# Adding a graph kernel's old rows to a block's sum by an identity matmul on TensorE, with ScalarE copying the bank back

## The diff under test

In the five chunks ahead of the last, the block's old rows enter the sum in PSUM by one more matmul, with the identity matrix as weights, that closes the accumulation. ScalarE then copies the bank over the block's rows, ahead of its copy of the block's next indices, and counts `acc_added`; VectorE's add is gone there, and it builds the next `hot` only. In the last chunk VectorE adds as before. TensorE's hardware loop over groups 1 to 3 becomes three copies of its body; ScalarE's loop starts one group earlier, with the copies in it; VectorE waits for ScalarE's copies once, behind the last of these chunks.

```diff
--- before.py
+++ after.py
@@ -549,6 +549,17 @@
                         act.activation(xr[:, u, :], xT[:, bass.ds(g * UN + u, 1), :], ACT.Copy
                                        ).then_inc(S["xr_ready"], 1)
 
+            def summed(s, g, us=range(UN)):
+                for u in us:
+                    act.wait_ge(S["agg_done"], (g + s * NG) * UN + (UN + u + 1))
+                    act.activation(acc[:, bass.ds(g * UN + u, 1), :], b(AG[u])[:, 0:D], ACT.Copy
+                                   ).then_inc(S["acc_added"], 1)
+
+            def sum_and_index(s, g):
+                for u in range(UN):
+                    summed(s, g, (u,))
+                    index_group(s, g + 1, (u,))
+
             def keep_carried(s):
 
                 act.wait_ge(S["sort_done"], s + 1)
@@ -567,8 +578,9 @@
                 keep_carried(s)
                 next_records(s + 1)
                 index_group(s, 0, range(2, UN))
-                with act.Fori(1, NG) as g:
-                    index_group(s, g)
+                with act.Fori(0, NG - 1) as g:
+                    sum_and_index(s, g)
+                summed(s, NG - 1)
 
             def more(s, k):
                 act.wait_ge(R["table_ready"], k + 1)
@@ -756,7 +768,7 @@
             def sort_chunk_piece(s, g):
                 sort_piece(S, g + s * NG, g * PIECES[s] + sum(WIDE[:s]), PIECES[s], SPAN[s])
 
-            def aggregate(Q, n, u, tiles, fetched_tiles, own=None):
+            def aggregate(Q, n, u, tiles, fetched_tiles, own=None, onto=None):
                 pe.wait_ge(Q["acc_added"], n * UN + used(AG, u))
                 if own is not None:
 
@@ -771,7 +783,9 @@
                 for j in range(tiles):
                     last = pe.matmul(b(AG[u])[:, 0:D], lhsT=hot[:, u * NJ + j, :],
                                      rhs=fetched[:, u * NJ + j, :],
-                                     start=(j == 0 and own is None), stop=(j == tiles - 1))
+                                     start=(j == 0 and own is None), stop=(j == tiles - 1 and onto is None))
+                if onto is not None:
+                    last = pe.matmul(b(AG[u])[:, 0:D], lhsT=ident[:, :], rhs=acc[:, onto, :], start=False, stop=True)
                 last.then_inc(Q["agg_done"], 1)
 
             def sum_group(s, g, us=range(UN), last=False):
@@ -780,7 +794,8 @@
                     tiles = TAIL[s] if last and u == UN - 1 else POP[s]
                     ahead = (NG * sum(POP[:s]) if u < UN - 1 else (NG - 1) * sum(POP[:s]) + sum(TAIL[:s]))
                     aggregate(S, g + s * NG, u, tiles, g * POP[s] + (ahead + tiles),
-                              own=g + (s * NG + 1) if u == s else None)
+                              own=g + (s * NG + 1) if u == s else None,
+                              onto=g * UN + u if s < SC - 1 else None)
 
             project(0)
             base(0)
@@ -819,7 +834,7 @@
                 pe.wait_ge(S["table_ready"], s + 1)
                 open_sort(s + 1)
                 sort_chunk_piece(s + 1, 0)
-                with pe.Fori(1, NG - 1) as g:
+                for g in range(1, NG - 1):
                     sum_group(s, g)
                     sort_chunk_piece(s + 1, g)
                 sort_chunk_piece(s + 1, NG - 1)
@@ -1064,10 +1079,9 @@
             def hot_block(s, g, u):
                 weighted_hot(S, TAB[s] + g * (UN * POP[s]), g + s * NG, u, POP[s])
 
-            def add_and_next(s, g, us=range(UN), last=False):
+            def next_hot(s, g, us=range(UN), last=False):
 
                 for u in us:
-                    add_block(S, g + s * NG, g, u)
                     if last:
                         hot_block(s + 1, 0, u)
                     else:
@@ -1163,19 +1177,20 @@
 
                 block_hot(s + 1, blk_const)
                 running_count(run_const, CC)
-                add_and_next(s, 0, range(0, 2))
+                next_hot(s, 0, range(0, 2))
                 place_count(s + 1)
                 top(s + 1)
-                add_and_next(s, 0, range(2, UN))
+                next_hot(s, 0, range(2, UN))
                 dve.wait_ge(S["rec_ready"], s + 1)
                 build_chunk_piece(s + 1, 0)
                 keep_top(s + 1)
                 with dve.Fori(1, NG - 1) as g:
                     build_chunk_piece(s + 1, g)
-                    add_and_next(s, g)
+                    next_hot(s, g)
                 build_chunk_piece(s + 1, NG - 1)
                 take_table(S, TAB[s + 1], POP[s + 1], s + 1)
-                add_and_next(s, NG - 1, last=True)
+                next_hot(s, NG - 1, last=True)
+            dve.wait_ge(S["acc_added"], (SC - 1) * NG * UN + UN)
             dve.drain()
             dve.sem_inc(S["calm"], 1)
```

## The computation

```python
def gnn(x, edge_row, edge_col, edge_val, weight_l, bias_l, weight_r, bias_r):
    h = x @ weight_l
    msgs = edge_val[:, None] * h[edge_col]
    agg = segment_sum(msgs, edge_row, num_segments=3125)
    return agg + bias_l + x @ weight_r + bias_r

x = x + gnn(layernorm(x), src, dst, edge_weight, ...)
x = x + ffn(layernorm(x)[None], ...)[0]   # top-1 of 8 experts, 256 -> 1024 -> 256, with a capacity
```

## The kernel as it stood

| | before |
|---|---|
| median of 3 runs | 899.2 us (897.76 to 900.45) |
| the profiled execution: time / span | 899.83 us / 898.1 us |
| TensorE matmul busy | 694.9 us (77%) |
| TensorE weight load busy | 582.8 us (65%) |
| VectorE busy | 672.8 us (75%) |
| ScalarE busy | 231.2 us (26%) |
| GpSimd busy | 522.5 us (58%) |

### Its profile

How to read it: one execution, slowest core, us unless ns; L and a number is a source line. 1 busy time by engine, 2 the same in 40 slices (tenths; PEclk the granted TensorE clock), 3 DMA queues, 4 the chain that set the end, 5 groups by cost and what they waited for, 6 DMA issues and landing times.

```text
span 898.1 us, 15064 instructions
## 1 busy us (share of the span) xinstructions
PE 694.9 (77%) x4538; PEld 582.8 (65%) x4538; DVE 672.8 (75%) x1768; ACT 231.2 (26%) x527; POOL 522.5 (58%) x537
## 2 busy tenths in 40 slices
PE   0796688768677977788758786778763999999992
PEld 0584567557556765566647665657652999999992
DVE  5979988898689968996898975477754676666652
ACT  3441000100010101000000001223231677777750
POOL 5003565777777777777777777777714044444422
PEclk9997699679988989698989996687865999999997
DMA  7112222333333333333333336555523444545400
GB/s 196 59 61 71 77 87 84 100 100 104 104 101 102 106 105 101 103 95 103 104 106 106 103 104 199 164 164 163 160 85 100 126 118 116 136 117 124 114 10 9
DMA packets 52043, 96.28 MB, mean 107 GB/s; under 512 B 10312, under 2 KB 34840, under 8 KB 51992
## 3 DMA queue, kind: packets, MB, share of 16 engines
q0 software_dynamic: 27136, 64.67, 26.2%
q1 hardware_dynamic: 24568, 30.71, 10.8%
q10 hardware_dynamic: 288, 0.26, 0.1%
HBM read 83.06 MB, written 13.76 MB: 108 GB/s over the span
## 4 chain that ended last, share of the span: by engine, by line
PE 48%; DVE 28%; issue 10%; DVEq 4%; DMA 4%; POOL 4%; ACT 1%; ACTq 0%; POOLq 0%; SPq 0%
PE bank L772 14%; PE ps_sort L752 7%; PE bank L905 7%; PE bank L907 7%; PE bank L906 7%; DVE late L1032 6%; DVE early L1059 4%; DVE late L296 3%; POOL landed L441 3%; DMA landed<-h_rows,idx 2%; DVE rank L1016 2%; DVE nodes L1078 2%; PE bank L718 2%; DVE steps L986 1%; PE bank L765 1%
## 5 line engine op out<-in xcount | busy, mean ns | idle before, releaser
L441 POOL DMA_INDIRECT landed<-h_rows,idx x440 | 423.3, 962 | 212.4 <-issue 120.1
L772 PE MATMUL bank<-landed,early 128*128 128x256 f32 x880 | 256.8, 444 | 77.5 <-issue 44.2
L772 PEld LDWEIGHTS bank<-landed,early 128*128 128x128 f32 x880 | 183.5, 219 | 130.8 <-issue 61.7
L542 ACT ACTIVATE idx<-t_dst 128x3 uint32 (+4 forms) x150 | 30.4, 204 | 477.3 <-PE bank L772 477.3
L752 PE MATMUL ps_sort<-late 125*128 125x150 bf16 x1650 | 129.3, 242 | 28.2 <-DVE late L1032 27.9
L752 PEld LDWEIGHTS ps_sort<-late 125*128 125x128 bf16 x1650 | 122.1, 104 | 38.2 <-DVE late L296 31.3
L1059 DVE TENSOR_SCALAR early<-iota_node,t_src,t_w 128x128 f32<-128x128 f32 x450 | 130.4, 356 | 0.2 <-issue 0.2
L1032 DVE TENSOR_SCALAR late<-iota_rank,rank 125x512 bf16<-125x512 f16 (+1 forms) x425 | 125.8, 364 | 0.0
L1078 DVE TENSOR_TENSOR nodes<-nodes,bank 128x256 f32<-128x256 f32 (+1 forms) x150 | 61.9, 412 | 68.2 <-PE bank L772 67.5
L465 POOL DMA_INDIRECT landed<-norm_rows,row_from x32 | 34.8, 1087 | 113.2 <-ACT row_from L634 73.9
L1379 DVE TENSOR_TENSOR hid<-early,hid 128x490 fp32r<-128x490 f32 x64 | 42.6, 666 | 48.0 <-ACT early L655 47.9
(11 more groups left out here) (200 smaller groups left out, 1023.4 us busy)
## 6 DMA issues: line engine op xcount, KB each, us to landing
late<-in_L_ffn_w_dram SPq DMA_DIRECT2D x16, 1024.0 KB, 5.4
landed<-h_rows,idx POOLq DMA_INDIRECT x440
h_rows<-early SPq DMA_DIRECT2D x5, 640.0 KB, 3.3
norm_rows<-early SPq DMA_DIRECT2D x5, 640.0 KB, 3.7
nodes<-in_x_dram SPq DMA_DIRECT2D x4, 640.0 KB, 12.1
out_dram<-nodes SPq DMA_DIRECT2D x4, 640.0 KB
nodes<-in_x_dram SPq DMA_DIRECT2D x1, 512.0 KB
out_dram<-nodes SPq DMA_DIRECT2D x1, 512.0 KB
```

The source lines that it names most:

```text
L441: pool.indirect_dma_start(fetched[:, u * NJ + j, :], None, h_rows, bass.IndirectOffsetOnAxis(ap=idx[:, u, j:j + 1], axis=0)).then_inc(Q["f ...
L772: last = pe.matmul(b(AG[u])[:, 0:D], lhsT=hot[:, u * NJ + j, :], rhs=fetched[:, u * NJ + j, :], start=(j == 0 and own is None), stop=(j == ...
```

## A guess before measuring

GpSimd's gathers were taken to pace the kernel where the change acts. 8 us won in the first chunk plus 2 us later, less 1 us for index copies, gave 9 us less: 890 us, 8 times in 10 between 881 and 900 us.

## Measured

Slower: a run takes 3.6% more time than it did.

| | before | changed |
|---|---|---|
| median | 899.1 us (897.76 to 900.45) | 930.8 us (930.12 to 931.28) |
| the profiled execution: time / span | 899.83 / 898.1 us | 931.12 / 929.4 us |
| TensorE matmul busy | 694.9 us | 725.8 us |
| VectorE busy | 672.8 us | 635.4 us |
| ScalarE busy | 231.2 us | 264.1 us |

The estimated ratio is 1.0365, 95% interval 1.0328 to 1.0401 (the two medians alone give 1.035). The changed kernel is 31.7 us slower, where 9 us less was forecast.

A forecast was written before the change was run, and what follows sets the result against it.

The forecast's parts named there:

- step 3: On TensorE, 125 added matmuls of 0.42 to 0.44 us, 53 us, fit its room (about 71 of 90 us busy).
- Step 1: From 200 to 560 us, GpSimd's gathers 1.25 us apart pace the kernel; only about 3 us can be won there.
- Step 2: On ScalarE, each index copy comes one matmul (0.42 us) and one bank copy (0.42 us) later; costs 1 us.
- way to the slower side: Behind 200 us, 31 GpSimd waits for later index copies each show about 0.3 us: 908 us; slower given 0.12.
- Step 4: First chunk: about 10 us less VectorE work, some 8 us reaching GpSimd's waits; 2 us more from later waits.
- Step 5: TensorE loses its waits for VectorE's adds, 20.8 us, and the issue gaps at the loops' turns, 31.1 us.

## Review

### Why the prediction was wrong

**The main cause.** The kernel took 930.8 us instead of 899.1 us because GpSimd, which paces this stretch with one gather each 1.25 us, got its first indices of each new chunk too late and stood 7 to 11 us for them. ScalarE got the copy of the finished sums as a second job and runs its program in order: at the end of a chunk it copied all five banks of the last group before the next chunk's first index copy, so this copy waited for the last block's matmuls where it used to wait for the first block's. At the five chunk boundaries GpSimd stood 11.17, 8.32, 8.33, 7.50 and 9.07 us, 44.4 us in all, where it had stood about 8.5 us in all, and the last gather came 32.2 us later. With only this wait added to the kernel before, and nothing else of the change, the kernel took 921.6 us against 898.8 us. With the order mended at four of the five boundaries and all else as changed it took 904.0 us, and the one boundary left alone still cost GpSimd a wait of 9.09 us. The rest of the loss, about 10 us, is in the main that the identity matmuls lengthen the group that the late index copy waits for (step 3).

**Step 1, that the gathers pace the stretch: right.** The forecast said that GpSimd's spacing of 1.25 us, not TensorE or VectorE, sets the time there. The changed kernel took 125 adds off VectorE, and VectorE's busy time fell from 672.8 to 635.4 us while the kernel slowed by 31.7 us; GpSimd's idle time ahead of its gathers rose by 32.4 us, and that is the loss.

**Step 2, that an index copy comes only one bank copy and one matmul later: the step that failed.** The forecast priced the new work ahead of an index copy at one bank copy (0.42 us, measured 0.38 us) and one identity matmul (0.42 us, measured 0.43 us at full clock), which is what the loop has, where ScalarE alternates block by block. It did not follow ScalarE's program out of the loop, to the line behind it that copies all five blocks at once. There the index copy stands behind five blocks' sums: at the second boundary block 0's bank was copied at 253.07 us and its index copy ran at 261.08 us. The forecast's way to the slower side, 0.3 us at each of 31 existing waits, 908 us, looked at the right wait and at the wrong place: the long waits came at the boundaries, at four of which there had been 0.3 to 1.2 us.

**Step 3, that TensorE has room for the identity matmuls: right in the loop, wrong at the boundary.** The forecast counted 53 us of matmul time as slack. Each block's product is two matmul instructions, 0.43 to 0.45 us together on the chain of work from 251 to 261 us, where the granted clock was 1.00. The forecast's 0.42 us was the mean record of one such instruction; it did not see that a product is two (880 instructions for 440 gathered tiles), and the price came out right by luck, for full clock: behind a wait, at half the clock, the pair took 0.85 us. TensorE's busy time rose by 31 us in all. In the kernel with the last group of each chunk as before, 100 blocks still had their identity product, and the time was below that of before. But the products of the other 25 blocks lengthen just the group that the late index copy waits for: leaving out these 25 alone took the changed kernel from 930.8 to 919.2 us, or from 31.7 to 21.9 us above the kernel before. In that run's trace, of a slower execution (924.0 us), GpSimd's five boundary waits sum to 37.5 instead of 44.4 us; three of them are 2.2 us shorter, and the other two hardly change. So the 25 products are worth about 10 us, with several us of doubt.

**Step 4, what VectorE's relief brings: a gain is there without the boundary waits, 6 us instead of 9 us, but how much of it is VectorE's stays open.** The forecast had 8 us from the first chunk and 2 us later, less 1 us. With the boundary order out of the way, the last group of each chunk being summed as before, the kernel took 892.5 us, 6.3 us below the kernel before (0.4 to 0.9% by the interval). Of this the first chunk gave less than forecast: its closing wait stayed (5.79 us beside 5.48 us) and only came 2.4 us earlier (the gather behind it at 154.51 us instead of 156.89 us). The wait of 2.51 us in its middle and those of 1.2 to 1.5 us in later chunks were gone. But with only TensorE's loop written out, and every add still on VectorE, these later waits were gone as well, and the last gather started at 648.53 us, beside 647.35 us here and 654.45 us in the kernel before. That kernel took 897.4 us, with a ratio of 0.9963 to 1.0018. By the medians 4.9 of the 6.3 us come on top of the written-out loop, and the intervals of the two ratios just do not meet; but the two traces, of executions of 895.6 and 896.3 us, do not show where these 4.9 us lie. So the forecast's path, from less work on VectorE through GpSimd's waits, is not shown for the gain.

**Step 5, that TensorE would lose its waits for VectorE and its issue gaps: wrong in half.** Waits for VectorE's adds, 20.8 us from 110 to 560 us, are gone, and waits for ScalarE's copies of 6.5 us stand in their place. The gaps called issue, which the forecast put down to the loop's turns, grew from 31.1 to 58.0 us in the same window. Four gaps of 6.6 us at the boundaries, 26.4 us, are waits for the late gathered rows, which the profile puts under that name:

```profile
PE bank L784 <- issue: 58.0, 23, 6.6
...
PE bank L784 <- ACT nodes L555: 6.5, 8, 1.4
```

These are the lines of TensorE's waits from 110 to 560 us in the changed kernel (total, times, longest). The gaps of 6.6 us have the cause of the loss behind them and are no cost of the written-out code. With TensorE's loop written out and nothing else changed, there were 46.8 us of gaps called issue from 95 to 600 us, none over 5.0 us, where the kernel before had 35.7 us, and no change of the time that could be measured. So the loop's turns are not, in the main, what these gaps are.

### What to carry to other kernels

When an engine gets a second job, follow its program in order past the end of every loop, and ask at each seam what now stands ahead of the instruction that feeds the pacing engine. A mean wait of 0.3 us inside the loop says nothing of the seam between two stages, where work that alternated block by block may be done in one batch. An idle engine is not a free one: ScalarE was busy 28% of the time in the changed kernel, and what counted was that one small copy of 0.2 us had to wait its turn behind five others, and so for the matmuls of all five blocks.

### What the runs showed of the hardware

A gather of 128 rows held its spacing of 1.25 us (0.95 us of work, 0.30 us of issue) whatever TensorE, VectorE and ScalarE did beside it: the mean was 958 to 962 ns in every kernel of this study. TensorE's clock after the waits at the boundary was lower. Behind the 6.60 us wait, from 260.76 to 267.36 us, six sum matmul instructions took 2.90 us at a granted clock of 0.50 of full speed, the 1.2 GHz level. Six in the group ahead took 1.46 to 1.56 us, where the granted clock was 1.00, the 2.4 GHz level. The first six behind the waits of 6.60, 6.62 and 6.57 us at three other boundaries took 2.90 us as well.
